# A fused cross-attention and MoE kernel: sums in seven units over two banks, routing last on VectorE, and the first pair's transfers in another order

## The chip, the cores and the metric

The kernel runs on one core of one Trainium2 chip. The metric is the device time of one execution in microseconds (us). The engines are named as in the profile: PE is TensorE's matrix products (PEld its weight loads), DVE is VectorE, ACT is ScalarE, POOL is GpSimd, SP is SyncE (SPq its DMA queue).

## The reference, cut down

```python
x   = x + tanh(g_xattn) * attention(layernorm(x), ctx)     # x: 8 x 100 x 256, ctx: 8 x 1444 x 256
out = x + tanh(g_ffn) * moe(layernorm(x))

def attention(a, ctx):            # 16 heads of 128
    q, k, v = (a @ Wq) / sqrt(128), ctx @ Wk, ctx @ Wv
    return (softmax(q @ k.T) @ v) @ Wo

def moe(h):                       # 800 tokens, 64 experts of width 176
    s = softmax(h @ gate.T)
    w, e = top_k(s, 6);  w = w / sum(w)
    # each expert takes its first 150 tokens, in order of token and rank
    y[t] = sum over k of w[t, k] * (silu(h @ Wg[e]) * (h @ Wu[e])) @ Wd[e]
    return y + (silu(h @ Sg) * (h @ Su)) @ Sd          # a shared expert of width 352
```

## The kernel before, in words

**Precision.** A float32 product is split in three: each operand is an fp16 "hi" and a bf16 "lo", and `products` (L1241 to L1246) adds hi·hi, hi·lo and lo·hi. So every operand is made twice: ACT rounds hi, then DVE or POOL subtracts it from the float32 to get lo.

**Attention by reordering.** Wq and Wk are multiplied into one 256x256 matrix per head, Wv and Wo into another, N. So the scores are (x M_h) times the context itself, the weighted sums are of the context itself, and the output is the weighted sum times N_h, added over heads (`heads_out`, the Y product).

**Pairs and steps.** The 8 batches go in 4 pairs. A batch has 1600 (head, token) rows: 13 tiles of 128, the last of 64. A pair is 26 steps, one tile each. Pair 0 is written out (`pair(0, True, False)`), pairs 1 and 2 run in a loop (`Fori`), pair 3 is written out with five more steps in which the last batch is finished. In each step:
- PE multiplies the scores of tile s (L1343, four quarters into `scores`; each waits until the tile before has been through its exponentials), then a "fill" (the next rows of q, or a piece of N in pair 0, into `fill_bank`; some steps have two), then weighted sums of an earlier group of tiles, then at times Y and the products of routing.
- DVE takes the maximum (`largest_half` L1024 twice, `largest` L1032 to L1039), then, when four quarters of exponentials are there, turns the 128x1536 probabilities over (`turn_over`, L1083, called T in the prediction).
- ACT makes the exponentials (L785, four of 361 columns with their row sums) and rounds the transposed probabilities to pt_hi (L765).
- POOL subtracts for pt_lo (L623, 128x1536), between which it splits the pieces of the next contexts (`split`, L609 and L613) that SP loads.
- SP loads context pieces (L462), each of which waits until POOL is done with the piece two before, so that two pieces are in flight.

**Weighted sums.** Two tiles make a group of 256 columns (groups 0 to 4; group 5 has the last three tiles, 320 columns). `PV` says in which step which of the 12 context chunks of a group are added: a group takes two steps (group 4 three). Both halves of D = 256 go at once, half 0 into bank 5 and half 1 into bank 6 (`acc`). When a group is done, DVE multiplies both halves by the inverse row sums (`scaled`, L1066, behind T in the same step), ACT rounds to ut_hi (L795, ahead of pt_hi), and DVE subtracts for ut_lo (`weighted_low`, L1075) in the next step (`UT_LOW`), between the two halves of the maximum. Only then may PE start the next group:

```python
if c0 == 0:
    pe.wait_ge(s_accfree, i * 2 * NG * DC + (j * NG + g) * DC + 1)
```

The inverse row sums of a group come from `sums` (two_sum L1048 to inv_t L1058) in the group's first step, ahead of T.

**Routing of a finished batch** runs in 12 stages, one a step, from the Y step on (`ROUTE_AT`: step 16 for the first batch of a pair, 29, that is step 3 of the next pair, for the second). DVE has stages 0, 1, 4, 6 (L978 to L981), 7 (L984 to L988; the last is hot, 100x384), 8 (L993, L994), 10 (L1003 to L1006, the last is seen) and 11 (L1009 to L1016). Each of its instructions waits for the one before (`link`). Stages from 1 on stand between the maximum and the sums, ahead of T.

**Other transfers in pair 0.** After the first 8 column pieces of batch 0 SP issues 1 MB of Wv, half of the 12 row pieces, 1 MB of Wo, and the other half; 2 MB more follow. While batch 1 is loaded (20 pieces), it zeroes what the MoE needs in DRAM: 15 parts of the 9600 expert rows `xn_rows` out of the zero tile `row`, then the two sum arrays `moe_sum` (L496, 95 partitions each), and it writes the number of an absent token into column D of every row in 5 parts of one-word writes (L492, out of `empty`). The first routing waits for all of them (`s_zero`, `s_mark`).

Of the kernel before, what the change touches and what calls it, by code (L numbers as in the profile page):

```python
# [22 lines left out]
ALU = mybir.AluOpType  # L23
# [31 lines left out]
NTOK = B * S  # L55
# [10 lines left out]
SUMP = 95  # L66
assert (NTOK + CAP) % SUMP == 0 and DUMP == 128 * SP_
# [84 lines left out]
ALL_STEPS = STEPS + 5  # L152
ROUTE_AT = {0: 16, 1: 29}
SUM_AT = {}
UT_LOW = {}
for _a, (_j, _g, _c0, _c1) in PV.items():
    if _c0 == 0:
        SUM_AT[_a] = (_j, _g)
    if _c1 == KC:
        UT_LOW[_a + 1] = (_j, _g)  # L160
# [56 lines left out]
ROW_PARTS, MARK_PARTS = 15, PIECES - 15  # L217
assert SP_ % ROW_PARTS == 0 and CAP % MARK_PARTS == 0
PIECE_AT = {0: {}, 1: {}}
for _k in range(PIECES):  # L220
    PIECE_AT[0].setdefault(15 + _k // 2, []).append(_k)
    PIECE_AT[1].setdefault(1 + _k if _k < CT_PIECES else 9 + (_k - CT_PIECES) // 2, []).append(_k)
# [5 lines left out]
def gated_cross_attention_moe(nc, x, ctx_rows, ctx_cols, wq_t, wk_t, wv_t, wo, g_xattn, g_ffn, gate_t,  # L228
# [4 lines left out]
    moe_sum = [nc.dram_tensor(f"moe_sum{n}", [NTOK + CAP, D], F32, kind="Internal").ap() for n in range(2)]  # L233
# [4 lines left out]
    with stack:  # L238
# [12 lines left out]
        acc = ps[:, 5:7, :]  # L251
        yps = ps[:, 7, :]
# [28 lines left out]
        empty = hotpos[:].rearrange("p k e -> p (k e)").bitcast(U32)[0:E, 0:CAP]  # L281
# [104 lines left out]
        s_z, s_zero, s_mark = sem("s_z"), sem("s_zero"), sem("s_mark")  # L386
# [58 lines left out]
        def _(sp):  # L445
# [26 lines left out]
            rows8 = lambda w, n: w[n * half * HD:(n + 1) * half * HD, :].rearrange("(h p) d -> p h d", p=HD)  # L472
            sp.dma_start(wv_raw[:, 0:half], rows8(wv_t, 0)).then_inc(s_wn, 16)
# [10 lines left out]
            def zero_part(k):  # L484

                if k < ROW_PARTS:
                    part = slice(k * SP_ // ROW_PARTS, (k + 1) * SP_ // ROW_PARTS)
                    sp.dma_start(xn_rows[0:DUMP].rearrange("(p r) d -> p r d", p=128)[:, part],
                                 row[:, 0:1].to_broadcast([128, SP_ // ROW_PARTS, RW])).then_inc(s_zero, 16)
                else:  # L490
                    part = slice((k - ROW_PARTS) * CAP // MARK_PARTS, (k - ROW_PARTS + 1) * CAP // MARK_PARTS)
                    sp.dma_start(xn_rows[0:DUMP, D:D + 1].rearrange("(p r) d -> p (r d)", p=E)[:, part], empty[:, part].bitcast(F32),  # L492
                                 allow_slow_non_contiguous=True).then_inc(s_mark, 16)

            def zero_sums(n):
                sp.dma_start(moe_sum[n].rearrange("(p r) d -> p r d", p=SUMP),  # L496
                             row[0:SUMP, 0:1, 0:D].to_broadcast([SUMP, (NTOK + CAP) // SUMP, D])).then_inc(s_zero, 16)

            sp.wait_ge(s_z, 2)
            for k in range(PIECES):  # L500
                context(1, [k])
                if k == ROW_PARTS:
                    sp.wait_ge(s_zero, 16 * ROW_PARTS)
                    for n in range(2):
                        zero_sums(n)
                zero_part(k)
# [68 lines left out]
        def _(pool):  # L575
# [10 lines left out]
            nc.gpsimd.memset(row[:, 0], 0.0).then_inc(s_z, 1)  # L586
            nc.gpsimd.iota(empty, [[1, CAP]], base=NTOK, channel_multiplier=0).then_inc(s_z, 1)
# [3 lines left out]
            def split(n, j, k, guard):  # L591
# [4 lines left out]
                if guard and k == CT_PIECES:  # L596
                    pool.wait_ge(s_accfull, (n - 1) * NG * DC)
                    pool.sem_inc(s_seen, 1)
# [66 lines left out]
            def pair(i, first, last):  # L665

                for s in range(ALL_STEPS if last else STEPS):
# [13 lines left out]
                    for k in PIECE_AT[1].get(s, []):  # L681
                        split(2 * i + 1, 1, k, not first)
# [36 lines left out]
        def _(sc):  # L719
# [37 lines left out]
            def probs_high(i, s):  # L757
# [5 lines left out]
                if off == 0 and not (isinstance(i, int) and i == 0 and j * NG + g < 2):  # L763
                    sc.wait_ge(s_accfull, i * 2 * NG * DC + (j * NG + g - 1) * DC)
                nc.scalar.activation(pt_hi[g % 2][:, :, off:off + m], pt[:, :, 0:m], ACT.Copy).then_inc(s_phi, 1)  # L765

            def pair(i, first, last):
# [7 lines left out]
                for s in range(ALL_STEPS if last else STEPS):  # L775
                    fills = fills_at(s, first, last) if s < STEPS else []
                    for f in fills[0:1]:
                        fill_hi(f)
                    if s < STEPS:
                        n = i * STEPS + s  # L780
                        sc.wait_ge(s_max, n + 1)
                        if not (first and s == 0):
                            sc.wait_ge(s_turn, n)
                        for k in range(tile_subs(s)):
                            nc.scalar.activation(probs[:, k, 0:KQ], scores[:, k], ACT.Exp, bias=neg_max[:, k:k + 1], scale=1.0,  # L785
                                                 accum_out=part_sum[:, s % TILES, k:k + 1]).then_inc(s_exp, 1)
                    for f in fills[1:2]:
                        fill_hi(f)
                    for at, a in events_at(s, first):
                        if a in PV and PV[a][3] == KC:  # L790
                            j, g, _, _ = PV[a]
                            w = group_width(g)
                            for c in range(DC):
                                sc.wait_ge(s_uscale, (i + at) * 2 * NG * DC + (j * NG + g) * DC + c + 1)
                                nc.scalar.activation(ut_hi[:, c, g * 256:g * 256 + w], acc[:, c, 0:w], ACT.Copy).then_inc(s_uhi, 1)  # L795
                    if s < STEPS:
                        probs_high(i, s)
                    for at, a in events_at(s, first):
                        if a - 1 in Y_STEP:
                            j = Y_STEP[a - 1]  # L800
                            sc.wait_ge(s_yfree, 2 * (i + at) + j + 2)
                            sc.dma_start(x1_rows[bass.ds(2 * (i + at) + j, 1)].rearrange("o s d -> (o s) d"), x1_pair[0:S, j]).then_inc(s_yst[j], 16)
                        for j, stage_no in routing_at(a, s >= STEPS):
                            route(2 * (i + at) + j, stage_no)

# [87 lines left out]
        def _(dve):  # L893
# [49 lines left out]
            def route(b, stage_no, j):  # L943
# [12 lines left out]
                if stage_no == 0:  # L956

                    if isinstance(b, int) and b == 0:
                        dve.wait_ge(s_zero, 16 * (ROW_PARTS + 2))
                        dve.wait_ge(s_mark, 16 * MARK_PARTS)  # L960
# [99 lines left out]
            def scaled(i, j, g):  # L1060

                n, w = (2 * i + j) * NG + g, group_width(g)
                dve.wait_ge(s_invt, n + 1)
                for c in range(DC):
                    dve.wait_ge(s_accfull, n * DC + c + 1)
                    nc.vector.tensor_tensor(acc[:, c, 0:w], acc[:, c, 0:w], inv_t[:].rearrange("p k q -> p (k q)")[:, 0:w],  # L1066
                                            ALU.mult).then_inc(s_uscale, 1)

            def weighted_low(i, j, g):

                n, w = (2 * i + j) * NG + g, group_width(g)
                for c in range(DC):
                    dve.wait_ge(s_uhi, n * DC + c + 1)
                    cols = slice(g * 256, g * 256 + w)
                    nc.vector.tensor_tensor(ut_lo[:, c, cols], acc[:, c, 0:w], ut_hi[:, c, cols], ALU.subtract).then_inc(s_accfree, 1)  # L1075
# [10 lines left out]
            def pair(i, first, last):  # L1086
# [7 lines left out]
                for s in range(ALL_STEPS if last else STEPS):  # L1094
                    fills = fills_at(s, first, last) if s < STEPS else []
                    if s < STEPS:
                        largest_half(i, s, 0)
# [3 lines left out]
                    if s < STEPS:  # L1101
                        if tile_subs(s) > 2:
                            largest_half(i, s, 1)
                        largest(i, s)
                    for f in fills[0:1]:
                        fill_lo(f)
                    for at, a in events_at(s, first):
                        if s >= STEPS and a in PV and PV[a][3] == KC:
                            scaled(i + at, *PV[a][0:2])
                    for at, a in events_at(s, first):  # L1110
                        for j, stage_no in routing_at(a, s >= STEPS):
                            if stage_no > 0:
                                route(2 * (i + at) + j, stage_no, j)
                    for at, a in events_at(s, first):
                        if a in SUM_AT:
                            sums(i + at, *SUM_AT[a])
                    if s < STEPS:
                        turn_over(i, s)
                    for at, a in events_at(s, first):
# [448 lines left out]
```

## Time and profile before

| | |
|---|---|
| median of 3 runs | 1415.03 us (1413.25 to 1418.08) |
| the profiled execution | 1414.01 us, of which the span from the first to the last instruction is 1412.4 |
| PE busy | 1262.8 us, 89% of the span |
| DVE busy | 978.8 us, 69% |
| POOL busy | 763.4 us, 54% |
| ACT busy | 653.6 us, 46% |
| mean granted clock of TensorE | 0.967 of full speed |

All figures of a row in this document come from that one execution. The attention part runs from the start of step 0.0, at 42 us, to about 1107; the experts follow. In a timeline, the first number is the start in us from the span's start, the second the duration (of several, where it ends in x2 or more), and the bracket at the end the idle time ahead with what ended it. In a table of waits the engine and line that wait stand left of the arrow, and what they wait for right of it.

### The profile page before, as it was taken

How to read it: one execution, taken by the hardware profiler on the slowest of the kernel's cores; microseconds unless marked ns; L12 is line 12 of the kernel's file. 1: busy time of each engine (PE TensorE's matmuls, PEld its weight loads, DVE VectorE, ACT ScalarE, POOL GpSimd, SP SyncE). 2: the span in 40 equal slices, each digit the busy share in tenths (PEclk: the TensorE clock that was granted, in tenths of full speed). 3: DMA queues.
4: the chain of work that ended last, by engine and by line, in shares of the span. 5: the costliest groups of instructions: out<-in, count | busy, mean ns of one | idle time of the engine just before them, and what ended most of it. 6: DMA issues, size and time to landing. Idle time of an engine off the chain costs nothing.

```text
span 1412.4 us, 44413 instructions
## 1 busy us (share of the span) xinstructions
PE 1262.8 (89%) x17040; PEld 954.2 (68%) x17040; DVE 978.8 (69%) x2468; ACT 653.6 (46%) x1652; POOL 763.4 (54%) x637
## 2 busy tenths in 40 slices
PE   7689979998998999799899989988997999999991
PEld 6467758876865877576678767765876666666660
DVE  5367846887678688757886786787776466666661
ACT  4345523544344345334443543444343357777670
POOL 3444534654456565255565545555334347878773
PEclk9989999999999999999999999999999999999995
DMA  6372541110101211010111101112000659999984
GB/s 211 108 211 93 164 80 37 30 35 22 33 22 37 56 34 34 20 39 22 28 53 47 33 22 39 27 26 61 20 26 19 160 126 222 228 224 222 211 189 91
DMA packets 124796, 118.70 MB, mean 84 GB/s; under 512 B 37576, under 2 KB 114604, under 8 KB 124604
## 3 DMA queue, kind: packets, MB, share of 16 engines
q1 hardware_dynamic: 108027, 98.54, 25.7%
q0 software_dynamic: 15696, 16.74, 7.0%
q8 instruction: 126, 2.06, 0.6%
q10 hardware_dynamic: 880, 0.82, 0.2%
q14 instruction: 67, 0.54, 0.1%
HBM read 83.35 MB, written 32.66 MB: 82 GB/s over the span
## 4 chain that ended last, share of the span: by engine, by line
PE 39%; DVE 26%; issue 11%; DMA 8%; SPq 6%; ACT 4%; POOL 4%; DVEq 1%; POOLq 0%; ACTq 0%
PE ps L1245 24%; PE ps L1343 11%; DVE ps L1024 6%; DMA moe_sum<-eo,xe 4%; DVE pt L1083 3%; ACT probs L785 3%; POOL pt_lo L623 2%; DVE neg_max L1039 2%; PE ps L1504 2%; DVE ps L1066 2%; DVE ut_lo L1075 2%; DVE row_inv L1055 2%; SPq L462 1%; DMA wd<-in_ed_t 1%; DMA raw<-in_ctx_rows 1%
## 5 line engine op out<-in xcount | busy, mean ns | idle before, releaser
L623 POOL TENSOR_TENSOR pt_lo<-pt,pt_hi 128x1536 bf16<-128x1536 f32 (+1 forms) x104 | 311.4, 2994 | 340.9 <-ACT pt_hi L765 336.8
L1245 PE MATMUL ps<-pt_hi,c_hi 128*128 128x256 f16 (+1 forms) x1152 | 323.1, 280 | 41.2 <-DVE ut_lo L1075 41.1
L1245 PE MATMUL ps<-pt_hi,c_lo 128*128 128x256 f16 (+1 forms) x1152 | 322.5, 280 | 0.0
L1245 PE MATMUL ps<-pt_lo,c_hi 128*128 128x256 bf16 (+1 forms) x1152 | 322.4, 280 | 0.0
L785 ACT ACTIVATE probs<-ps,neg_max 128x361 f32<-128x361 f32 x400 | 219.5, 562 | 221.9 <-DVE neg_max L1039 221.9
L1343 PE MATMUL ps<-ct_hi,q_hi 128*32 128x361 f16 x3200 | 265.1, 321 | 22.6 <-ACT probs L785 18.7
L1083 DVE STREAM_TRANSPOSE pt<-probs 128x1536 f32<-128x1536 f32 (+1 forms) x104 | 176.8, 1700 | 139.4 <-POOL pt_lo L623 87.1
L1343 PE MATMUL ps<-ct_lo,q_hi 128*32 128x361 bf16 x3200 | 264.1, 319 | 0.0
L1343 PE MATMUL ps<-ct_hi,q_lo 128*32 128x361 f16 x3200 | 263.9, 319 | 0.0
L765 ACT ACTIVATE pt_hi<-pt 128x1536 f16<-128x1536 f32 (+1 forms) x104 | 148.8, 1430 | 194.8 <-DVE pt L1083 194.8
L708 POOL DMA_INDIRECT moe_sum<-eo,xe x128 | 196.5, 1535 | 63.5 <-issue 36.8
L1024 DVE TENSOR_REDUCE ps<-ps 128x2 f32<-128x722 f32 x200 | 179.7, 909 | 36.9 <-PE ps L1343 36.4
L1245 PEld LDWEIGHTS ps<-pt_hi,c_hi 128*128 128x128 f16 x1152 | 113.8, 99 | 82.1 <-issue 41.0
L1343 PEld LDWEIGHTS ps<-ct_hi,q_hi 128*32 128x32 f16 x3200 | 86.3, 97 | 76.7 <-ACT probs L785 23.0
L1245 PEld LDWEIGHTS ps<-pt_hi,c_lo 128*128 128x128 bf16 x1152 | 113.9, 99 | 19.4
L1245 PEld LDWEIGHTS ps<-pt_lo,c_hi 128*128 128x128 f16 x1152 | 114.0, 99 | 18.8
L1343 PEld LDWEIGHTS ps<-ct_hi,q_lo 128*32 128x32 bf16 x3200 | 86.7, 98 | 37.5
L1343 PEld LDWEIGHTS ps<-ct_lo,q_hi 128*32 128x32 f16 x3200 | 86.5, 97 | 32.4
L1245 PE MATMUL ps<-xt_hi,m_hi 128*128 128x200 f16 (+1 forms) x256 | 65.4, 255 | 28.3 <-DVE q_lo L916 26.9
L795 ACT ACTIVATE ut_hi<-ps 128x256 f16<-128x256 f32 (+1 forms) x96 | 35.2, 393 | 112.4 <-DVE ps L1066 112.3
L1504 PE MATMUL ps<-wd,hid 64*75 64x256 f32 x256 | 83.5, 406 | 0.0
L785 ACT ACTIVATION_READ_ACCUMULATOR probs<-ps,neg_max 128x1 f32 x400 | 81.0, 203 | 0.0
(173 smaller groups left out, 2495.4 us busy)
## 6 DMA issues: line engine op xcount, KB each, us to landing
wgu<-in_egu_t SPq DMA_DIRECT2D x64, 352.0 KB
xn_rows<-row SPq DMA_DIRECT2D x15, 802.5 KB
raw<-in_ctx_rows SPq DMA_DIRECT2D x376, 32.0 KB, 1.7
raw<-in_ctx_cols SPq DMA_DIRECT2D x64, 180.5 KB, 2.3
xe<-xn_rows SPq DMA_DIRECT2D x64, 150.6 KB
wd<-in_ed_t SPq DMA_DIRECT2D x64, 88.0 KB
wd<-in_ed_t SPq DMA_DIRECT2D x64, 64.0 KB
n_hi<-in_wv_t SPq DMA_DIRECT2D x2, 1024.0 KB, 6.3
```

Of the source, the lines that this page charges most:

```text
L623: nc.gpsimd.tensor_tensor(pt_lo[g % 2][:, :, off:off + m], pt[:, :, 0:m], pt_hi[g % 2][:, :, off:off + m], ALU.subtract).then_inc(s_plo, 1)
L708: nc.gpsimd.indirect_dma_start(moe_sum[k % 2][:, :], bass.IndirectOffsetOnAxis(ap=xe[:, k, h, D:D + 1].bitcast(U32), axis=0), eo[:, k % NO ...
L765: nc.scalar.activation(pt_hi[g % 2][:, :, off:off + m], pt[:, :, 0:m], ACT.Copy).then_inc(s_phi, 1)
L785: nc.scalar.activation(probs[:, k, 0:KQ], scores[:, k], ACT.Exp, bias=neg_max[:, k:k + 1], scale=1.0, accum_out=part_sum[:, s % TILES, k:k ...
L795: nc.scalar.activation(ut_hi[:, c, g * 256:g * 256 + w], acc[:, c, 0:w], ACT.Copy).then_inc(s_uhi, 1)
L1024: nc.vector.tensor_reduce(ps[:, 2 * h + 1, beside:beside + 2], scores[:, 2 * h:2 * h + 2], AX.X, ALU.max, negate=True).then_inc(s_part, 1)
L1039: ins = nc.vector.scalar_tensor_tensor(out=quarter(neg_max, g, m), in0=quarter(two_max, 0, m), scalar=LOG_PSCALE, in1=quarter(odd_max, 0, ...
L1055: ins = nc.vector.tensor_copy(quarter(row_inv, h, m), quarter(row_sum, 0, m))
L1083: nc.vector.transpose(pt[:, :, 0:m * QB].rearrange("p b (k q) -> p k b q", q=QB), probs[:, 0:m, :].rearrange("p k (b q) -> p k b q", q=QB) ...
L1245: ins = nc.tensor.matmul(dst, l, r, start=first and n == 0, stop=last and n == len(steps) - 1)
L1343: ins = nc.tensor.matmul(scores[g * QB:(g + 1) * QB, k], l, r[:, g, 0:KQ], start=n == 0, stop=n == len(steps) - 1, tile_position=(0, g * QB))
L1504: ins = nc.tensor.matmul(dst[:, h * D:(h + 1) * D], hid[0:FB, k2, 1, slots], wd[0:FB, k, 1], start=False, stop=True)
```

## The change

- A batch has seven units of sums instead of six groups: groups 0 to 4 with both halves side by side in one bank (512 columns), and group 5 as two units of 320 columns, one half each. Units alternate between banks 5 and 6 (`sums_of`). PE waits, ahead of a unit, for the reading of the unit two before, not of the last.
- The reading of a unit (`scaled`, ut_hi, `weighted_low`) moves to the step after its last product (`READ_AT`): one operation for both halves.
- DVE's order in a step was: half 0 of the maximum, ut_lo, half 1, maximum, first fill, routing, sums, T, scaled, second fill, Y's addition. It becomes: both halves, maximum, scaled, first fill, sums, T, ut_lo, routing, second fill, Y's addition.
- ACT's order was: first fill, exponentials, second fill, ut_hi, pt_hi. It becomes: first fill, exponentials, ut_hi, pt_hi, second fill.
- Y and the start of routing come one step later (17 and 30). The steps behind the last pair are written out by hand, with the last group summed and read by halves.
- SP loads all 12 row pieces of batch 0 and the first two pieces of batch 1 ahead of Wv and Wo. The splits of batch 1 on POOL come two steps later in pair 0 (`FIRST_PIECE_AT`).
- The zero rows carry their marks (`row` holds them in column D), so the one-word writes are gone; there are 16 row parts on 75 partitions and 4 sum parts on 128, spread by `ZERO_AT`.

```diff
-        PV[_o + 2 * _g + 3] = (_j, _g, 0, 6)
-        PV[_o + 2 * _g + 4] = (_j, _g, 6, 12)
+        PV[_o + 2 * _g + 3] = (_j, _g, _g, 0, 6)
+        PV[_o + 2 * _g + 4] = (_j, _g, _g, 6, 12)
     for _n in range(3):
-        PV[_o + 11 + _n] = (_j, 4, 4 * _n, 4 * _n + 4)
-    PV[_o + 14] = (_j, 5, 0, 6)
-    PV[_o + 15] = (_j, 5, 6, 12)
-Y_STEP = {16: 0, 29: 1}
+        PV[_o + 11 + _n] = (_j, 4, 4, 4 * _n, 4 * _n + 4)
+    for _u in range(2):
+        PV[_o + 14 + _u] = (_j, 5, 5 + _u, 0, 12)
+UNITS = 7
+Y_STEP = {17: 0, 30: 1}
...
+        def sums_of(j, u):
+
+            w = group_width(unit_group(u))
+            n = DC if u < NG - 1 else 1
+            return ps[:, 5 + (u + j) % 2, 0:n * w].rearrange("p (c q) -> p c q", c=n)
...
             sp.dma_start(wv_raw[:, 0:half], rows8(wv_t, 0)).then_inc(s_wn, 16)
-            context(0, range(CT_PIECES, CT_PIECES + KC // 2))
             sp.dma_start(wo_raw[:, 0:half], rows8(wo, 0)).then_inc(s_wn, 16)
-            context(0, range(CT_PIECES + KC // 2, PIECES))
...
+                n, k = divmod(k, SC)
+                if n < ROW_PARTS:
+                    experts = slice(n * E // ROW_PARTS, (n + 1) * E // ROW_PARTS)
+                    sp.dma_start(xn_rows[0:DUMP].rearrange("(e h q) d -> h q e d", h=SC, q=SP_)[k, :, experts],
+                                 row[0:SP_, k:k + 1].to_broadcast([SP_, E // ROW_PARTS, RW])).then_inc(s_zero, 16)
...
+                    for at, a in events_at(s, first):
+                        if a in READ_AT:
+                            weighted_high(i + at, *READ_AT[a])
+                    probs_high(i, s)
                     for f in fills[1:2]:
                         fill_hi(f)
...
+                    for h in range(tile_subs(s) // 2):
+                        largest_half(i, s, h)
+                    largest(i, s)
                     for at, a in events_at(s, first):
-                        if a in UT_LOW:
-                            weighted_low(i + at, *UT_LOW[a])
+                        if a in READ_AT:
+                            scaled(i + at, *READ_AT[a])
...
+                        if a in SUM_AT:
+                            sums(i + at, *SUM_AT[a])
+                    turn_over(i, s)
                     for at, a in events_at(s, first):
+                        if a in READ_AT:
+                            weighted_low(i + at, *READ_AT[a])
+                    for at, a in events_at(s, first):
+                        for j, stage_no in routing_at(a, False):
                             if stage_no > 0:
                                 route(2 * (i + at) + j, stage_no, j)
...
-                        pe.wait_ge(s_accfree, i * 2 * NG * DC + (j * NG + g) * DC + 1)
+                        n = (2 * i + j) * UNITS + u
+                        if not isinstance(n, int) or n >= 2:
+                            pe.wait_ge(s_accfree, n)
```

## Rows read from the trace of the kernel before

**Rows 1.** Windows: steps 0.5–0.9, 1.14–1.18, 0.14–0.18, and step 1.0 to 2.0.

```profile
core 0: us, PE busy (x) PEld busy (x) DVE busy (x) ACT busy (x) POOL busy (x), PEclk, DMA share, GB/s
101.60:149.90 48.30, 48.30 (x705) 36.80 (x703) 39.08 (x97) 26.52 (x61) 22.80 (x17) 1.00 0.30 93
449.60:506.50 56.90, 55.27 (x802) 43.50 (x800) 40.81 (x102) 23.07 (x56) 32.66 (x32) 1.00 0.20 53
182.10:249.10 67.00, 57.46 (x802) 44.27 (x801) 36.20 (x90) 23.18 (x56) 26.57 (x26) 0.92 0.29 51
324.60:582.70 258.10, 237.35 (x3666) 184.66 (x3664) 193.98 (x484) 110.74 (x272) 138.89 (x122) 0.99 0.13 35
```

**Rows 2.** Waits, whole span: us in total, times, longest.

```profile
DVE pt L1083 <- ACT probs L785: 51.2, 36, 2.4
...
PE ps L1245 <- DVE ut_lo L1075: 41.5, 30, 2.4
```

**Rows 3.** Waits from 42.1 to 324.6, pair 0.

```profile
PE ps L1245 <- DVE ut_lo L1075: 0.6, 1, 0.6
```

**Rows 4.** Timeline of DVE, 402 to 430: start, us, operation, idle before.

```profile
402.15 1.74 DVE L1083 STREAM_TRANSPOSE pt<-probs 128x1536 f32<-128x1536 f32 x1
...
410.48 1.78 DVE L1083 STREAM_TRANSPOSE pt<-probs 128x1536 f32<-128x1536 f32 x1 [2.35 <-ACT probs L785]
...
413.63 0.74 DVE L1075 TENSOR_TENSOR ut_lo<-ps,ut_hi 128x256 bf16<-128x256 f32 x2
...
416.50 0.17 DVE L978 RECIPROCAL esum<-esum 100x1 f32<-100x1 f32 x1
...
421.17 1.74 DVE L1083 STREAM_TRANSPOSE pt<-probs 128x1536 f32<-128x1536 f32 x1
...
425.82 0.16 DVE L984 TENSOR_REDUCE wsum<-top 100x1 f32<-100x6 f32 x1
...
427.87 0.60 DVE L988 TENSOR_TENSOR hot<-iota_e,topf 100x384 bf16<-100x384 f32 x1
...
428.77 1.78 DVE L1083 STREAM_TRANSPOSE pt<-probs 128x1536 f32<-128x1536 f32 x1 [0.29 <-DVE hot L988]
```

**Rows 5.** Timeline of ACT and POOL, 405 to 418.

```profile
408.16 0.56 ACT L785 ACTIVATE probs<-ps,neg_max 128x361 f32<-128x361 f32 x1 [2.75 <-DVE neg_max L1039]
...
405.58 3.10 POOL L623 TENSOR_TENSOR pt_lo<-pt,pt_hi 128x1536 bf16<-128x1536 f32 x1 [4.38 <-ACT pt_hi L765]
...
414.88 3.10 POOL L623 TENSOR_TENSOR pt_lo<-pt,pt_hi 128x1536 bf16<-128x1536 f32 x1 [4.83 <-ACT pt_hi L765]
```

**Rows 6.** Timeline of POOL and DVE, where DVE operations take long.

```profile
398.58 1.24 DVE L1048 TENSOR_TENSOR two_sum<-part_sum 64x8 f32<-64x8 f32 x1
...
589.63 3.10 POOL L623 TENSOR_TENSOR pt_lo<-pt,pt_hi 128x1536 bf16<-128x1536 f32 x1 [12.26 <-ACT pt_hi L765]
...
591.26 1.50 DVE L1009 TENSOR_SCALAR over<-pos 100x6 f32<-100x6 f32 x1
```

**Rows 7.** Timeline of DVE, stages 10 and 11 of routing, 449 to 463.

```profile
449.62 0.42 DVE L1003 TENSOR_TENSOR hotpos<-hot,ps 100x256 f32<-100x256 bf16 x1
...
451.64 0.19 DVE L1006 TENSOR_TENSOR seen<-seen,mask 100x64 bf16<-100x64 bf16 x1
...
458.64 1.02 DVE L1009 TENSOR_SCALAR over<-pos 100x6 f32<-100x6 f32 x1
...
462.68 0.17 DVE L1016 CAST scat_u<-scat 100x6 uint32<-100x6 f32 x1
```

**Rows 8.** Timeline of POOL, first row pieces and the first pt_lo.

```profile
38.29 0.40 POOL L609 TENSOR_SCALAR c_hi<-raw 128x256 f16<-128x256 f32 x1 [3.94 <-DMA raw<-in_ctx_rows]
...
69.17 3.08 POOL L623 TENSOR_TENSOR pt_lo<-pt,pt_hi 128x1536 bf16<-128x1536 f32 x1
```

**Rows 9.** Timeline of SyncE's queue and POOL, 174 to 196.

```profile
174.05 5.97 SPq L496 DMA_DIRECT2D moe_sum<-row  x2
...
180.06 8.15 SPq L492 DMA_DIRECT2D xn_rows<-hotpos  x1
...
195.90 0.40 POOL L609 TENSOR_SCALAR c_hi<-raw 128x256 f16<-128x256 f32 x1 [16.46 <-DMA raw<-in_ctx_rows]
```

More of the change, by code:

```diff
@@ L65 @@
 DUMP = E * CAP
-SUMP = 95
-assert (NTOK + CAP) % SUMP == 0 and DUMP == 128 * SP_
+SUMR = -(-(NTOK + CAP) // 256) * 256
 RW = D + 1 + E
@@ L789, in pair @@
                     for at, a in events_at(s, first):
[L790 to L798, printed above, removed]
                         if a - 1 in Y_STEP:
[L800 to L803, printed above, removed]
+                            keep_x1(i + at, Y_STEP[a - 1])
+                        for j, stage_no in routing_at(a, False):
                             route(2 * (i + at) + j, stage_no)
+                if last:
+                    for u in range(4, UNITS):
+                        weighted_high(i, 1, u)
+                    keep_x1(i, 1)
             pair(0, True, False)
@@ L1092, in fill_lo, with residual @@
                         q_low(n, f[1], f[2])
[L1094 to L1097, printed above, removed]
-                    for at, a in events_at(s, first):
-                        if a in UT_LOW:
-                            weighted_low(i + at, *UT_LOW[a])
[L1101 to L1104, printed above, removed]
+                def residual(i, j):
+                    dve.wait_ge(s_yfull, 2 * i + j + 1)
+                    dve.wait_ge(s_xin[j], 16 * (i + 1))
+                    nc.vector.scalar_tensor_tensor(out=x1_pair[0:S, j], in0=yps[0:S, 0:D], scalar=gates[0:S, 2:3], in1=x1_pair[0:S, j],
+                                                   op0=ALU.mult, op1=ALU.add).then_inc(s_yfree, 1)
+                for s in range(STEPS):
+                    fills = fills_at(s, first, last)
+                    for h in range(tile_subs(s) // 2):
+                        largest_half(i, s, h)
+                    largest(i, s)
+                    for at, a in events_at(s, first):
+                        if a in READ_AT:
+                            scaled(i + at, *READ_AT[a])
                     for f in fills[0:1]:
@@ L1125, in pair @@
                         if a in Y_STEP:
-                            j = Y_STEP[a]
-                            dve.wait_ge(s_yfull, 2 * (i + at) + j + 1)
-                            dve.wait_ge(s_xin[j], 16 * (i + at + 1))
-                            nc.vector.scalar_tensor_tensor(out=x1_pair[0:S, j], in0=yps[0:S, 0:D], scalar=gates[0:S, 2:3], in1=x1_pair[0:S, j],
-                                                           op0=ALU.mult, op1=ALU.add).then_inc(s_yfree, 1)
-                        for j, stage_no in routing_at(a, s >= STEPS):
+                            residual(i + at, Y_STEP[a])
+                        for j, stage_no in routing_at(a, False):
                             if stage_no == 0:
                                 route(2 * (i + at) + j, stage_no, j)
+                if last:
+                    route(2 * i, 10, 0)
+                    scaled(i, 1, 4)
+                    weighted_low(i, 1, 4)
+                    route(2 * i, 11, 0)
+                    sums(i, 1, NG - 1)
+                    for u in range(NG - 1, UNITS):
+                        scaled(i, 1, u)
+                        weighted_low(i, 1, u)
+                    residual(i, 1)
             pair(0, True, False)
@@ new lines, in pair @@
+                for s in range(STEPS):
+                    fills = fills_at(s, first, last)
+                    j, t = divmod(s, TILES)
+                    if t == 0:
+                        pe.wait_ge(s_split, (2 * i + j) * PIECES + CT_PIECES)
+                    hp = min(((s + 1) * 128 - 1) // (2 * S), H // 2 - 1)
+                    if not first and s < TILES:
+                        pe.wait_ge(s_free, next_number(i - 1, hp, DC - 1) + 1)
+                    elif s == 0:
+                        pe.wait_ge(s_free, FIRST_FILLS)
+                    elif s < TILES and hp >= AHEAD:
+                        pe.wait_ge(s_free, fill_number(("q", hp, DC - 1), i, first) + 1)
+                    for k in range(tile_subs(s)):
+                        if s > 0 and k < tile_subs(s - 1):
+                            pe.wait_ge(s_exp, i * (STEPS * SUBS - SUBS) + subs_before(s - 1) + k + 1)
+                        elif s == 0 and not first and k < tile_subs(STEPS - 1):
+                            pe.wait_ge(s_exp, i * (STEPS * SUBS - SUBS) - tile_subs(STEPS - 1) + k + 1)
+                        ins = quarter_scores(s, j, k)
+                        if k % 2:
+                            ins.then_inc(s_scores, 1)
```

200 lines of the change are left out of this document (89 added, 111 removed).

## The prediction, made before the changed kernel was run

> **What bounds the kernel now.** I read the windows first, then the waits, then VectorE, ScalarE and POOL side by side in time. A step is one tile of 128 query rows; "2.14" is step 14 of pair 2, pairs counted from 0. The windows show TensorE (PE) busy for 237.35 of the 258.10 us from step 1.0 to step 2.0 [rows 1]: near its limit, not at it. The waits name what it lacks: 41.5 us for ut_lo of VectorE (DVE), in 30 places [rows 2], of which pair 0 has 0.6 [rows 3]; so 40.9 lie in pairs 1 to 3 and the steps that drain behind them. In pair 0 the losses are of another kind: steps 14 to 18 took 67.0 us there and 56.9 in pair 1 [rows 1].
>
> Why is ut_lo late? Follow DVE from 402 to 429 [rows 4]. T is the transposition of a step's probabilities; those of steps 1.7 to 1.10 begin at 402.15, 410.48, 421.17 and 428.77. T of step 1.8 begins 2.32 after that step's first exponential at 408.16 [rows 4, 5], for it needs all four; nothing comes from DVE in that gap unless routing stands there. Behind that T the sums are scaled and ut_lo is made between two reductions (413.63), and the maximum has ended when stage 6 of routing begins at 416.50, T+6.0. The row sums follow, then T of 1.9. From 410.48 to 428.77 DVE hardly rests: two steps take 18.29. It is the engine that is late, and PE's wait is its shadow.
>
> The third thing to see is POOL's pt_lo: it starts 3.43 after T (405.58 against 402.15) and takes 3.10 [rows 4, 5]. A DVE cast, scalar or two-input operation on SBUF alone that falls into such a stretch stands still until it ends: 1.50 for a 100x6 comparison whose end, 592.76, is that of POOL's 3.10 from 589.63, and 1.24 for two_sum [rows 6]. Free, one of 100x6 takes 0.17 [rows 7].
>
> **The change, part by part.** The sum is made against the profiled execution, 1414.01 (span 1412.4 and 1.6 around it), 1.0 below the median of the three runs. A measurement of this kernel can tell 0.3%, 4.2 us, from no change.
>
> *First pair, start.* The 12 row pieces no longer share SyncE's queue with two loads of 1 MB. POOL waited 3.94 for the first piece behind one of them and about as long behind the other [rows 8]; the pieces around these came after 1 to 2. So 2 to 3 each, and its first pt_lo, at 69.17 [rows 8] behind the last of the pieces, comes some 5.8 earlier at best. The weights move behind 12 pieces of this batch and two of the next; their first use is step 5, at 102 us and later, with 30 us to spare. What gives the gain back: the second fill of a step is now read by ScalarE behind pt_hi and by DVE behind T and routing, where both were earlier, and DVE must have done it before PE's next fill. In steps 5 to 9 PE sets the pace, five steps in 48.30 [rows 1], 19.3 for two. By laying the new orders beside each other I find two steps at 20.25: some 4 us over four such pairs, and 2 more in steps 1 to 3. Taken: 0. Bounds: -5.8 (fills hidden) and +4.
>
> *First pair, middle.* The zeroing of the two sums, 5.97, and the first one-word marks, 8.15, held SyncE's queue, and a row piece reached POOL 16.46 late [rows 9]. The marks are gone (they travel in the zero rows), and the sums are zeroed in four parts on 128 partitions instead of two on 95. The queue now passes 20 zeroing transfers; nobody waits for one before the first routing, and two context pieces are always ahead. Steps 14 to 18 then run as in pair 1: 56.9 for 67.0, -10.1 [rows 1]. Pair 1 carries routing of the batch before in these steps, pair 0 does not: another -2. Up to step 1.0 I add -1, since stages 7 and 8 no longer stand ahead of the sums. Bounds: -14 (all of that and one more) and, if four zeroing parts in a row make POOL wait again, -3. Taken -13.
>
> *Two banks.* PE no longer waits for ut_lo, since it fills the other bank while this one is read. All 40.9 of pairs 1 to 3 go [rows 2, 3]: -40.9. Bounds: 0 (DVE is as late as ever and PE waits for exponentials instead) and -40.9. I take the far end here and charge DVE separately. That two operations of 256 become one of 512 is worth under 0.1 a unit: nothing.
>
> *The routing.* This is what the wait turns into. Before, its stages stood between maximum and T. In a step without sums they filled the 2.32 of waiting; in one with sums they stood where the sums would have been held by POOL anyway. Bare, a step with reading and sums would go: maximum at T+6.0, the sums held until pt_lo ends at 417.98 [rows 5], and T 2.4 behind that as in step 1.7 (two_sum's end 399.82, T 402.15) [rows 4, 6]: 9.9. A step without: maximum T+4.65 (425.82, where stage 7 begins, less 421.17), and 2.32: 6.97. Together 16.9; with stages 6 and 7 it was 18.29 [rows 4], so these cost 1.4, about 0.7 each. Stage 10 fitted into the 2.32 and cost under 0.2. Stage 11, eight operations from 458.64 to 462.85 [rows 7], of which 1.0 was a hold that the sums would have had too: 2.7 by the same reckoning.
> After, T comes first, then ut_lo (0.58, estimated from two of 256 columns in 0.74 [rows 4]), then routing, and the 2.32 stays empty. Each us is then charged until the next reductions; only what lies between T+1.7 and T+3.43, before pt_lo, is free of the hold. Stage 6 stands in a step without reading and ends at T+3.2: 1.5 charged, +0.8 over before. Stage 7, behind ut_lo, reaches hot at T+3.48: if that slips in, +1.3. Stage 8, short and in a stretch without pt_lo: 0. Stage 10's fifth operation, seen, comes 2.0 behind its first [rows 7], so at T+4.3, inside pt_lo: held to T+6.53, +4.3. Stage 11's sixth is held as well and the rest meet POOL's next piece: ends near T+8, less what it cost before, +2.7. Together 9.1 a batch, for the six batches whose routing runs in pairs 1 to 3: +54.6. Bounds: 3 a batch (nothing held, the 2.32 missing in part), +18; 12 a batch, +72. I take 9.1 because the holds are rows, not guesses.
>
> *Drain.* The position product now stands ahead of the last third of unit 4, and the last group is summed and read by halves. The first costs at most what it gives, the second saves about 0.5. Taken -0.5; bounds -3 and +3.
>
> Sum: 0 - 13 - 40.9 + 54.6 - 0.5 = +0.2, so 1414.2 for such an execution, 1415 for the median. What follows, the experts' part, is only shifted.
>
> On hot the trace is at its edge. It took 0.60 at 427.87 [rows 4], begun 0.2 after pt_lo (424.60 to 427.70 by the same 3.43) had ended, so no row shows it met by a long POOL operation. The Trainium skill, SBUF — State Buffer, "Who interferes with whom", says that a VectorE instruction with two SBUF inputs contends with a GpSimd instruction that reads SBUF, and whichever starts first keeps the port for its whole length. By that rule two_sum's 1.24 is as it should be, and hot, 0.05 behind pt_lo's start, would lose 3 us each time: the sum would be some 21 higher, the second rival below.
>
> **The rivals.**
> *The routing finds room (1397).* After a fill PE has 2 us more a step, and a lag of DVE up to 1.2 us costs PE nothing, since it does its weighted sums meanwhile. If that hides a third of the 54.6, or the holds are shorter because T itself moved, the change gains 18: 1414.2 - 18 = 1396.2, 1397 for the median. For: PE's idle time in pair 1 is 21 us [rows 1], and every removed wait was PE's. Against: DVE back to back from 410 to 429 [rows 4]. Chance 0.32.
> *The routing is caught under pt_lo (1436).* Place: steps 11 and 24, stage 7, in the seven batches before the last. Price: held to T+6.53 and 0.4 behind, against 3.95, so 3.0 each, 21 in all. It decides from the second occurrence on (4.2 us). For: hot is 0.05 late by my working, and each delay ahead of it makes it certain. Against: 0.05 is less than I can work out. Chance 0.28.
> *The change does not do what it says:* the zero rows with marks, on 75 partitions, could be slower than those they replace, and DVE's first routing would wait for them. It comes some 60 us later. It is inside the -3 bound, no case of its own.
>
> **How the numbers follow.** Forecast (what the banks give, routing takes) 0.40, its own range 1407 to 1423; faster rival 0.32; slower rival 0.28. Of the forecast's 0.40, 0.05 lies below 1410.8, 0.24 within 0.3% and 0.11 above 1419.2 (what I have not costed is rather more waiting). So faster 0.37, same 0.24, slower 0.39. The range takes in both rivals to their centres and a little beyond, 1392 to 1437, and leaves about 0.1 outside on each side.
>
> **What would show it.** In the new profile: PE's wait for ut_lo near 0, and PE waiting for probs in its place; steps 0.14 to 0.18 in about 55 us and no wait of POOL above 5 in them; step 1.0 some 13 earlier; DVE waiting for exponentials more than the 51.2 us of before [rows 2], since routing has left that gap; seen above 2 us in six places; hot at 0.6 (forecast) or above 3 (slower rival); pair 1 as long as before or up to 5 us longer. I am wrong about DVE if pair 1 takes under 252: then DVE was not the bound. I am wrong about the first pair if step 1.0 comes less than 8 us earlier.

## The result, and the profile after

The changed kernel takes 1478.68 us in the median (1473.51 to 1488.72, 4 runs) where the kernel before took 1414.64: a ratio of 1.046 (95% interval 1.043 to 1.049). It is 64 us slower, and outside the range of the prediction. The profiled execution took 1477.89, its span 1476.3.

Windows of the kernel after. They stand for the same steps as three of [rows 1], here in this order: 0.14 to 0.18, step 1.0 to 2.0, and 1.14 to 1.18 (each from the end of one maximum to that of another, as before).

```profile
core 0: us, PE busy (x) PEld busy (x) DVE busy (x) ACT busy (x) POOL busy (x), PEclk, DMA share, GB/s
188.00:242.70 54.70, 54.45 (x797) 43.18 (x795) 35.68 (x82) 22.28 (x53) 28.40 (x27) 1.00 0.15 38
324.50:606.50 282.00, 247.45 (x3666) 188.44 (x3664) 201.40 (x464) 108.81 (x262) 138.60 (x122) 0.95 0.12 32
459.50:522.30 62.80, 58.06 (x799) 44.58 (x797) 41.53 (x94) 22.28 (x53) 32.34 (x29) 0.95 0.16 42
```

Step 1.0 comes at 324.5 where it came at 324.6, although steps 0.14 to 0.18 take 54.7 for 67.0. Steps 1.14 to 1.18 take 62.8 for 56.9, and a whole pair takes 282.0 for 258.1. Of these 23.9 us, 13.8 are PE idle (34.55 for 20.75) and 10.1 are PE busy longer with the same 3666 matmuls, at a granted clock of 0.95 for 0.99.

Waits of the whole span after: in total, times, longest.

```profile
DVE pt L1102 <- ACT probs L811: 107.1, 55, 2.4
...
PE ps L1368 <- ACT probs L811: 69.4, 29, 7.8
...
PE ps L1270 <- DVE q_lo L939: 49.1, 16, 11.8
...
DVE q_lo L939 <- ACT q_hi L747: 42.4, 33, 2.0
...
PE ps L1270 <- DVE ut_lo L1094: 2.1, 5, 0.6
```

and PE's wait for probs in the kernel before, whole span:

```profile
PE ps L1343 <- ACT probs L785: 18.7, 12, 8.7
```

PE's wait for ut_lo, 41.5 us [rows 2], is all but gone (2.1). In its place stand 69.4 for probs instead of 18.7, that is for the exponentials behind DVE's maximum; the longest is 7.8. DVE's own wait for exponentials has doubled, 107.1 for 51.2 [rows 2]: the gap that routing used to fill. Where the 7.8 comes from is seen in the timeline of DVE and POOL at step 1.11, and of PE behind it:

```profile
441.48 1.74 DVE L1102 STREAM_TRANSPOSE pt<-probs 128x1536 f32<-128x1536 f32 x1
443.13 0.65 DVE L1094 TENSOR_TENSOR ut_lo<-ps,ut_hi 128x512 bf16<-128x512 f32 x1
...
444.90 3.09 POOL L641 TENSOR_TENSOR pt_lo<-pt,pt_hi 128x1536 bf16<-128x1536 f32 x1 [4.04 <-ACT pt_hi L783]
444.94 3.46 DVE L1010 TENSOR_TENSOR hot<-iota_e,topf 100x384 bf16<-100x384 f32 x1
448.62 0.92 DVE L1046 TENSOR_REDUCE ps<-ps 128x2 f32<-128x722 f32 x1 [0.22 <-DVE hot L1010]
...
451.53 0.49 PE L1368 MATMUL ps<-ct_hi,q_hi 128*32 128x361 f16 x4 [7.81 <-ACT probs L811]
```

hot begins 0.04 behind pt_lo, at T+3.46, and takes 3.46 where it took 0.60 [rows 4]. By the rule of the Trainium skill that the prediction cites (SBUF — State Buffer, "Who interferes with whom") this is what two inputs in SBUF must bring where POOL has begun first; with 3.46 for 0.60 the trace agrees. The same befalls seen in six batches of eight, and the sixth operation of stage 11 in five (in one more it is the seventh). Their totals after, eight of each:

```profile
L1010 DVE TENSOR_TENSOR hot<-iota_e,topf 100x384 bf16<-100x384 f32 x8 | 24.8, 3103 | 1.2
L1036 DVE TENSOR_TENSOR scat<-scat,slot 100x6 f32<-100x6 f32 x8 | 15.2, 1902 | 1.2
L1028 DVE TENSOR_TENSOR seen<-seen,mask 100x64 bf16<-100x64 bf16 x8 | 14.4, 1805 | 1.2
```

Together 54.4 us; before they were 5.5, 1.3 and 1.5. And the clock around PE's wait of 7.8, by windows of 6 us:

```profile
447.00:453.00 6.00, 1.47 (x20) 0.76 (x24) 4.34 (x11) 1.20 (x4) 3.37 (x5) 0.62 0.13 27
453.00:459.00 6.00, 6.00 (x97) 3.91 (x90) 3.51 (x10) 0.84 (x1) 3.73 (x5) 0.81 0.12 30
```

The granted clock (the last number but two) is 0.62 and 0.81 of full speed: part of the time the engine runs at 1.2 instead of 2.4 GHz after it stood. The first four matmuls behind the wait take 0.49 together; from 455.4 on, four of the same shape take 0.32 to 0.33.

### The profile page after: what moved, and what is told of

Read it like the earlier page. It is cut to its first block, busy times and chain, and to the rows that moved or that the text cites. A ratio compares the mean times of both kernels' runs of the same rounds, so it can differ in the third digit from the quotient of the medians.

```text
span 1476.3 us, 44244 instructions
## 1 busy us (share of the span) xinstructions
PE 1283.6 (87%) x17040; PEld 960.8 (65%) x17040; DVE 999.0 (68%) x2388; ACT 644.2 (44%) x1612; POOL 764.1 (52%) x638
## 4 chain that ended last, share of the span: by engine, by line
DVE 34%; PE 24%; issue 13%; DMA 10%; ACT 9%; SPq 4%; POOL 4%; DVEq 1%; POOLq 0%; ACTq 0%
PE ps L1270 13%; PE ps L1368 10%; DVE ps L1046 8%; ACT probs L811 6%; DMA moe_sum<-eo,xe 6%; DVE pt L1102 5%; DVE neg_max L1061 3%; DVE row_inv L1077 3%; DVE two_sum L1070 2%; DMA wd<-in_ed_t 2%; POOL moe_sum L726 2%; DVE hot L1010 2%; DVE ut_lo L1094 1%; DMA raw<-in_ctx_cols 1%; DVE ps L1088 1%
## 5 line engine op out<-in xcount | busy, mean ns | idle before, releaser
L641 POOL TENSOR_TENSOR pt_lo<-pt,pt_hi 128x1536 bf16<-128x1536 f32 (+1 forms) x104 | 311.1, 2992 | 404.4 <-ACT pt_hi L783 402.1
L1368 PE MATMUL ps<-ct_hi,q_hi 128*32 128x361 f16 x3200 | 276.2, 334 | 73.0 <-ACT probs L811 69.4
L1270 PE MATMUL ps<-pt_hi,c_hi 128*128 128x256 f16 (+1 forms) x1152 | 322.2, 280 | 1.8 <-DVE ut_lo L1094 1.8
L1368 PE MATMUL ps<-ct_lo,q_hi 128*32 128x361 bf16 x3200 | 274.6, 332 | 0.0
L1368 PE MATMUL ps<-ct_hi,q_lo 128*32 128x361 f16 x3200 | 274.4, 332 | 0.0
L1102 DVE STREAM_TRANSPOSE pt<-probs 128x1536 f32<-128x1536 f32 (+1 forms) x104 | 176.8, 1700 | 122.5 <-ACT probs L811 107.1
L1046 DVE TENSOR_REDUCE ps<-ps 128x2 f32<-128x722 f32 x200 | 175.6, 910 | 36.2 <-PE ps L1368 32.7
L1368 PEld LDWEIGHTS ps<-ct_hi,q_hi 128*32 128x32 f16 x3200 | 89.6, 100 | 131.8 <-ACT probs L811 62.3
L1270 PEld LDWEIGHTS ps<-pt_lo,c_hi 128*128 128x128 f16 x1152 | 113.7, 99 | 18.4 <-issue 0.3
L1368 PEld LDWEIGHTS ps<-ct_hi,q_lo 128*32 128x32 bf16 x3200 | 90.2, 101 | 42.3
L1368 PEld LDWEIGHTS ps<-ct_lo,q_hi 128*32 128x32 f16 x3200 | 89.8, 101 | 37.0
L1270 PE MATMUL ps<-xet_hi,wgu_hi 128*112 128x150 f16 (+1 forms) x384 | 77.7, 229 | 0.3 <-DVE xet_lo L1183 0.3
```

Source lines behind the costliest of these rows:

```text
L641: nc.gpsimd.tensor_tensor(pt_lo[g % 2][:, :, off:off + m], pt[:, :, 0:m], pt_hi[g % 2][:, :, off:off + m], ALU.subtract).then_inc(s_plo, 1)
L1046: nc.vector.tensor_reduce(ps[:, 2 * h + 1, beside:beside + 2], scores[:, 2 * h:2 * h + 2], AX.X, ALU.max, negate=True).then_inc(s_part, 1)
L1102: nc.vector.transpose(pt[:, :, 0:m * QB].rearrange("p b (k q) -> p k b q", q=QB), probs[:, 0:m, :].rearrange("p k (b q) -> p k b q", q=QB) ...
L1270: ins = nc.tensor.matmul(dst, l, r, start=first and n == 0, stop=last and n == len(steps) - 1)
L1368: ins = nc.tensor.matmul(scores[g * QB:(g + 1) * QB, k], l, r[:, g, 0:KQ], start=n == 0, stop=n == len(steps) - 1, tile_position=(0, g * QB))
```

## The experiments

All times are medians. Each ratio is to the kernel before as measured beside that run; its medians there were 1415.37, 1415.25 and 1413.54, so a difference of a microsecond or two between two kernels is not resolved.

**Routing ahead of the sums.** The changed kernel, with one part undone:

```diff
                     for at, a in events_at(s, first):
+                        for j, stage_no in routing_at(a, False):
+                            if stage_no > 0:
+                                route(2 * (i + at) + j, stage_no, j)
+                    for at, a in events_at(s, first):
                         if a in SUM_AT:
                             sums(i + at, *SUM_AT[a])
                     turn_over(i, s)
```

(and the same lines taken out behind ut_lo).

> The changed kernel with VectorE's routing stages put back between the maximum and the sums, ahead of T; all else as changed. Theory A (the loss is routing behind T: hot 3.46, seen 2.35 and the sixth operation of stage 11 2.94 each stand still under pt_lo, nothing covers them, and PE's stalls lower its clock): nearly all of the 64 us comes back, and what the banks and the transfers save shows: 1395 to 1420, PE's wait for probs back under 25 us, clock 0.965. Theory B (the loss is the second fill, read late by ScalarE and VectorE, and the new order of the reading): at most half comes back, 1445 or more, and PE's wait for q_lo stays near 49 us.

Measured: 1405.86, ratio 0.9933 (0.991 to 0.9956). 73 us come back, more than the change had lost. Theory A holds for the greater part. But PE's wait for probs is 28.9, not under 25, and DVE waits 54.2 for q_hi:

```profile
DVE q_lo L939 <- ACT q_hi L747: 54.2, 38, 2.5
...
PE ps L1270 <- DVE q_lo L939: 37.5, 14, 10.9
```

So theory B is not dead; it is a second, smaller loss.

**Only the held stages ahead.** As the last, with `if stage_no in (7, 10, 11)` ahead of the sums and `if stage_no in (1, 4, 6, 8)` behind ut_lo.

> The changed kernel with only stages 7, 10 and 11 of routing (those caught under pt_lo) ahead of the sums; stages 1, 4, 6 and 8 stay behind T. Theory A1 (the hold under pt_lo is the cost): as fast as with all stages ahead, within 5 us. Theory A2 (any instruction between T and the next reductions is charged in full, held or not): 10 to 20 us slower than with all stages ahead, since about 3 us a batch of free operations stay charged.

Measured: 1416.27, ratio 0.9994 (0.998 to 1.0009), 10.4 behind the last, as A2 has it: stages that are not held are charged too. But they are the small part. The three stages with a held operation in them cost 62.4 of the 72.8 (1478.68 less 1416.27), six times as much.

**Stage 7 alone behind T.** `if stage_no == 7` behind ut_lo, all others ahead of the sums.

> The changed kernel with routing ahead of the sums (1405.9) except stage 7, which stays behind T: it puts a price on hot under pt_lo alone, seven times. If each hold of 3.4 and the 0.9 ahead of it go to the end of the span and nothing else: 7 x 4 = 28, less what the stage cost where it was, 1427 to 1434. If PE's stall also lowers its clock each time: 1435 to 1445. If PE's other work covers it: under 1415.

Measured: 1429.26, ratio 1.0106 (1.0089 to 1.0122): 23.4 more than with all stages ahead, 3.3 for each of seven. hot took 3.455 in the median. By the time it is the first of the three cases. PE's busy time rose by only 2.2 (1268.9 for 1266.7), but the mean granted clock was 0.958 in the profiled execution for 0.964, so a part played by the clock is not excluded. The busy time of two_sum rose by 5.8 too (38.9 for 33.1), so not all of the 23.4 is hot's own hold. It is close to the price that the second rival gave for the same seven places, 21.

**pt_lo in two instructions.** In the changed kernel:

```diff
-                nc.gpsimd.tensor_tensor(pt_lo[g % 2][:, :, off:off + m], pt[:, :, 0:m], pt_hi[g % 2][:, :, off:off + m], ALU.subtract).then_inc(s_plo, 1)
+                for b0 in (0, KC // 2):
+                    b = slice(b0, b0 + KC // 2)
+                    ins = nc.gpsimd.tensor_tensor(pt_lo[g % 2][:, b, off:off + m], pt[:, b, 0:m], pt_hi[g % 2][:, b, off:off + m], ALU.subtract)
+                ins.then_inc(s_plo, 1)
```

> The changed kernel (1478.7) with POOL's pt_lo as two instructions of 6 chunks each instead of one of 12; nothing else. If an SBUF operation of VectorE is held to the end of one POOL instruction: hot falls from 3.46 to 1.7 to 2.0, seen and the sixth operation of stage 11 lose half as well, some 4 us a batch for six or seven batches and PE's clock with it: 1440 to 1460. If it is held for as long as POOL works back to back: hot stays near 3.5 and the time within 5 us of 1478.

Measured: 1470.28, ratio 1.0399 (1.0354 to 1.0445). For the three held operations the mechanism is as the first of the two cases has it: hot takes 2.016 in the median for 3.466, seen 0.882 for 2.342, the sixth 1.479 for 2.937. All three lose 1.46 less, which is pt_lo whole (3.10) less its first half (1.64): in these 19 places (7, 6 and 6) DVE gets in between two POOL instructions that follow each other without a gap. In four other places it does not: two_sum, caught in the first half, is held to the end of the second. One of each kind, in which the two halves of pt_lo are merged to one row:

```profile
394.71 3.33 POOL L643 TENSOR_TENSOR pt_lo<-pt,pt_hi 128x768 bf16<-128x768 f32 x2
394.87 3.21 DVE L1073 TENSOR_TENSOR two_sum<-part_sum 64x8 f32<-64x8 f32 x1
...
438.16 3.54 POOL L643 TENSOR_TENSOR pt_lo<-pt,pt_hi 128x768 bf16<-128x768 f32 x2 [3.86 <-ACT pt_hi L786]
438.19 2.02 DVE L1013 TENSOR_TENSOR hot<-iota_e,topf 100x384 bf16<-100x384 f32 x1
```

What tells the two kinds apart is not shown. The time came out 10 above the expected span. The totals of DVE's groups give part of the reason:

```profile
L1073 DVE TENSOR_TENSOR two_sum<-part_sum 64x8 f32<-64x8 f32 x40 | 28.6, 716 | 1.3
...
L1013 DVE TENSOR_TENSOR hot<-iota_e,topf 100x384 bf16<-100x384 f32 x8 | 14.7, 1834 | 1.2
...
L1039 DVE TENSOR_TENSOR scat<-scat,slot 100x6 f32<-100x6 f32 x8 | 9.2, 1154 | 1.2
...
L1031 DVE TENSOR_TENSOR seen<-seen,mask 100x64 bf16<-100x64 bf16 x8 | 5.7, 711 | 1.2
```

The three fell by 24.8, yet DVE's whole busy time by 14.7: the seventh operation of stage 11 (dump_row) was now caught by the second half, 9.1 us over eight for 4.1, and two_sum rose by 4.5 in its two shapes. POOL meanwhile takes 328.0 instead of 311.1 for all pt_lo.

**The transfers alone.** The kernel before, its order of compute untouched, with the changed transfers (row pieces ahead of the weights, marks in the zero rows, zeroing in 16 and 4 parts, splits of batch 1 two steps later in pair 0).

> The kernel before with only the transfers of the changed one (row pieces ahead of the weights, marks in the zero rows, 16 and 4 zeroing parts, splits of batch 1 two steps later); its order of compute is unchanged. My forecast's term: the first pair gains its 67.0 to 56.9 and some 5 at the start, 1400 to 1406. Rival: the gain is taken back in pair 0, since its stages 13 to 18 only wait elsewhere: 1412 to 1416.

Measured: 1402.02, ratio 0.9916 (0.9888 to 0.9945), as forecast. The four parts of it were not run one by one.

**The computation alone.** The changed kernel with the transfers of before.

> The changed kernel with the transfers of the kernel before. If the transfers are worth about 13 whatever the order of compute: 1486 to 1495. If PE and VectorE are so late in pair 0 of the changed kernel that the pieces are hidden: 1476 to 1482.

Measured: 1488.50, ratio 1.0515 (1.0497 to 1.0534). The transfers are worth 13.3 in the old order and 9.8 in the new one (1488.50 less 1478.68), so the first of the two cases holds, if a little short. In the old order the gain ahead of step 1.0 is 18.0 in the profiled executions, and 4.1 are lost again behind it, as the table below shows. Two sum parts now hold SyncE's queue for 0.98 where two took 5.97 [rows 9] (kernel after, SyncE's queue):

```profile
168.11 0.98 SPq L515 DMA_DIRECT2D moe_sum<-row  x2
```

The Trainium skill (DMA: Bandwidth & Descriptors, "Why a DMA increments its semaphore by 16 and not by 1") says that such a transfer is spread over the largest number of DMA engines, at most 16, that divides the slowest dimension of both its sides. An estimate by that rule is 5 engines for the 95 partitions of before and 16 for the 128 of after. The direction of the two rows agrees; the parts were also made half as large, and no run separates the two.

**Two banks in the old order.** Units, banks and transfers as changed, but scaled, ut_hi and ut_lo where they were, routing ahead of the sums, second fill ahead of ut_hi, Y at 16 and 29.

```diff
-Y_STEP = {17: 0, 30: 1}
+Y_STEP = {16: 0, 29: 1}
...
-                    for h in range(tile_subs(s) // 2):
-                        largest_half(i, s, h)
-                    largest(i, s)
+                    largest_half(i, s, 0)
                     for at, a in events_at(s, first):
                         if a in READ_AT:
-                            scaled(i + at, *READ_AT[a])
+                            weighted_low(i + at, *READ_AT[a])
+                    if tile_subs(s) > 2:
+                        largest_half(i, s, 1)
+                    largest(i, s)
...
                     for at, a in events_at(s, first):
+                        if a + 1 in READ_AT:
+                            scaled(i + at, *READ_AT[a + 1])
```

> Units in two alternating banks and the changed transfers, but every engine's order as in the kernel before: scaled and ut_hi in the step of the last product, ut_lo between the halves of the next maximum, routing ahead of the sums, second fill ahead of ut_hi, Y at 16 and 29. The kernel before with the changed transfers alone took 1402. My forecast's term for the banks (all 40.9 of PE's waits for ut_lo go): 1361 to 1370. Rival (VectorE is as late as ever, PE then waits for exponentials instead, so the bank is worth a quarter or less): 1392 to 1402.

Measured: 1398.52, ratio 0.9889 (0.9872 to 0.9905), 3.5 under the transfers alone, which the two intervals do not tell from nothing. The rival is right, and this is the step on which the prediction stood or fell. PE's waits in pairs 1 to 3, first of the kernel with the transfers alone:

```profile
PE ps L1243 <- DVE ut_lo L1073: 39.1, 28, 2.4
PE ps L1341 <- ACT probs L784: 9.6, 10, 3.2
```

and with the two banks besides:

```profile
PE ps L1369 <- ACT probs L811: 45.8, 34, 3.1
```

39.1 us of one wait have gone and 36.2 of another have come.

**The second fill early.** The kernel with routing ahead of the sums, and besides (the same two lines moved on DVE, ahead of `weighted_low`):

```diff
+                    for f in fills[1:2]:
+                        fill_hi(f)
                     for at, a in events_at(s, first):
                         if a in READ_AT:
                             weighted_high(i + at, *READ_AT[a])
                     probs_high(i, s)
-                    for f in fills[1:2]:
-                        fill_hi(f)
```

> The changed kernel with routing ahead of the sums (1405.9) and, besides, the second fill read early again: by ScalarE ahead of ut_hi and pt_hi, by VectorE ahead of ut_lo. If the late reading of the second fill is what keeps that kernel behind the old compute order (1402): 1393 to 1402. If the fills have time enough: within 3 us of 1406.

Measured: 1383.61, ratio 0.9774 (0.9756 to 0.9793). 22.3 us under the kernel it starts from, where I had thought of 4 to 13, and faster than both the kernel before and the changed one. DVE's wait for q_hi is 8.1 us there, for 54.2.

**Only ScalarE's half of it** (the diff above, without the move on DVE).

> The changed kernel with routing ahead of the sums (1405.9) and only ScalarE's half of the second fill early, ahead of ut_hi and pt_hi; VectorE's half stays behind ut_lo. The kernel with both halves early took 1383.6. If the 22 us are pt_hi's 1.5 us ahead of q_hi: 1383 to 1388. If VectorE's place counts as much: 1392 to 1400.

Measured: 1386.81, ratio 0.9814 (0.9755 to 0.9873). That is 19.1 of the 22.3 us, inside the first of the two spans, so the order on ScalarE carries most of the gain. Its interval takes in that of the last, so what DVE's place adds is not resolved.

**The second fill early, routing behind T.** The changed kernel with the same two moves, on DVE ahead of routing.

> The changed kernel (1478.7) with routing still behind T, but the second fill read early: by ScalarE ahead of ut_hi, by VectorE ahead of routing. If routing delays the span through the fills it stands ahead of (PE's waits for q_lo, 49 us in the changed kernel against 27): 1455 to 1468. If it delays only through the next maximum: within 5 us of 1478.

Measured: 1463.81, ratio 1.0346 (1.0309 to 1.0382), 14.9 under the changed kernel: inside the first of the two spans. PE's wait for q_lo fell to 41.4, that for probs stayed at 70.3. So the fills do carry part of the loss, and the next maximum the rest: with the fills in order routing behind T costs 80.2 (1463.81 against 1383.61).

**The fastest with pt_lo in two instructions.**

> The fastest so far (routing ahead of the sums, second fill early, 1383.6) with pt_lo as two instructions. If holds under pt_lo still cost there (the sums, the first fill's subtraction): 1372 to 1381. If what is left is PE's own work and POOL's extra start: 1382 to 1390.

Measured: 1388.70, ratio 0.9821 (0.9777 to 0.9864): no gain, and inside the second of the two spans. hot takes 0.60 and the sixth 0.17 already in the kernel that it starts from, so there is nothing to cut on these. The holds that are left are those of two_sum, and the split did not shorten them: 34.0 us in all for 33.0, the four longest 2.73 to 3.04 for 2.59 to 2.89, again across both halves.

**The whole in one table.** Each column adds one part to the one on its left; the times are the stretches of the profiled executions between the same maxima, the last line the medians. With the reading, ut_lo also moved behind T, and Y and the start of routing moved by a step.

| us | before | transfers | + two banks | + reading a step later | + second fill late | + routing behind T (the change) |
|---|---|---|---|---|---|---|
| to step 1.0 | 324.6 | 306.6 | 306.1 | 306.5 | 322.2 | 324.5 |
| step 1.0 to 3.25 | 751.8 | 754.9 | 752.7 | 739.5 | 750.6 | 816.6 |
| from 3.25 on | 336.0 | 337.0 | 335.2 | 335.7 | 335.0 | 335.2 |
| median | 1415 | 1402.0 | 1398.5 | 1383.6 | 1405.9 | 1478.7 |

## Why the prediction was wrong

- **Two banks, -40.9: the step that failed.** I took the far end, saying that PE's wait was DVE's shadow, and then let the shadow go while its cause stayed. Measured in the old order: -2.2 in pairs 1 to 3, -3.5 in the median. The bound of 0 that I wrote down (PE waits for exponentials instead) was close to the true value, and my own first part spoke for it: DVE was the late engine.
- **Reading a step later: not costed.** It is worth 13.2 in pairs 1 to 3 (15 in the medians). scaled now stands ahead of T, where DVE often waits for the exponentials and it would be free; I argue this from the order, no run moves scaled alone.
- **First pair, start, 0: mis-sized.** The transfers alone brought the maximum of step 0.3 from 88.0 to 83.4, near my bound. The late second fill took back far more than the 6 that I allowed: 15.7 in pair 0. I worked it out for steps up to 0.12, those with N fills above all, and had nothing for the eight steps from 14 to 25 of pairs 0 to 2 that make two q fills each (`NEXT_Q`); from step 1.0 on the late fill costs another 11.1.
- **First pair, middle, -13: right in its place** (54.7 for 67.0, -12.3), though not in what follows it: from 0.18 to 1.0 the changed kernel needs 81.8, the one before 75.5.
- **Routing, +54.6: right in kind, too small.** Measured 72.8 (80.2 with the fills in order). The holds came where I put them: seen 2.34 (I had 2.2, from T+4.3 to T+6.53), the sixth of stage 11 2.94. Missing were hot, which I had at 0.6 and gave to the second rival with 21, and measured 23.4; and PE's clock, for which there was no term: 10.1 us more of PE busy in pair 1, 20.8 over the span (1283.6 for 1262.8), of which 16.9 go when routing is put back ahead of the sums (1266.7).
- **The rivals.** The second rival's mechanism happened in full, at 0.04 behind pt_lo where I had said 0.05. With it my routing term is 75.6, close to the 72.8, but partly by luck: the 75.6 is lateness of DVE alone, while the 72.8 holds some 17 us of slower matmuls, so the lateness itself cost less than I charged. Its total, 1436, is still 43 too low. In medians: banks and reading together brought 18.4 and not 40.9 (22.5 of the 43), the late fills cost 22.3 for which it had nothing net, and the routing gives 2.8 back.
- **Drain, -0.5:** not tested by itself. From 3.25 on all kernels agree within 2 us (335.0 to 337.0).

My test for the first pair failed: step 1.0 comes 0.1 us earlier and not 8, since the late second fill took back 15.7 of the 18.0 that the transfers gave. Pair 1 became 23.9 longer where I had at most 5. My test for DVE, a pair 1 under 252, was met by no kernel: the shortest took 255.4.

The version to keep is the changed kernel with routing ahead of the sums and the second fill ahead of ut_hi: 1383.61. There PE is busy for 238.50 of the 255.40 us of pair 1, and waits 27.9 in pairs 1 to 3 for probs, the largest wait left. One question stays open: how much of the loss of the changed kernel is the lower clock by itself, since no run kept the clock up while PE stood.

## What to carry to other kernels

A wait that is the shadow of a late engine doesn't go when its semaphore goes: before a buffer is doubled, add up the late engine's loop (here maximum, exponentials, T, maximum); if it is as long as the step, only work taken out of that loop counts, such as an operation moved into a wait that the loop has anyway. Here small VectorE operations with two inputs in SBUF cost their own length only when no long GpSimd instruction was at work (hot 0.60, or 3.46): put them where it isn't, or where the engine waits. On an engine that works in program order, what a bank must be emptied by goes ahead of what has a step of slack.

## What the runs showed of the hardware

A DVE operation held by POOL can get in between two POOL instructions that follow each other without a gap (hot 3.47 with pt_lo whole, 2.02 with it in two, in all seven places where it was caught), but does not always: two_sum was held across both halves in four places (2.65 to 3.21). Halving pt_lo was worth little here: it cost POOL 17 us in all and moved part of the hold to the next operation, for 8.4 us gained. And idle time of PE was seen to cost more than itself: in pair 1, 13.8 us more idle went with 10.1 us more busy at the lower clock.
